# Two groups of bf16 matmuls with unread results at TensorE's beginning

### What is the reference?

```
for l in range(3):
    scores = leaky(si[:, :, None] + sj[:, None, :] + attn_b[l])      # si, sj: x @ attn_w halves
    attn = softmax(where(mask, scores, -inf))
    agg = einsum('bij,bjd->bid', attn, x)                            # "mixing"
    h = layernorm(x + agg, g1[l], beta1[l])
    ff = gelu(h @ W1[l] + b1[l]) @ W2[l] + b2[l]
    x = layernorm(h + ff, g2[l], beta2[l])
x = layernorm(x0 + x)
x = layernorm(x + gat(x, adj))                                       # one graph attention layer
```

### What was edited?

A helper issues n matmuls of bf16 operands, 128x128 stationary and 512 columns moving, that write `ff[:, 0:2]`; nothing reads what they write. It is called twice in slot -1: 16 matmuls between `mixing` and `pair_spread`, and 5 between `z_turn` and `next_half`. No wait or signal is added.

```diff
+                def keep_busy(n):
+                    for _ in range(n):
+                        pe.matmul(ff[:, 0:2].rearrange("p t d -> p (t d)"), ident_b[:], m01[:, :, :].rearrange(
+                            "p t n -> p (t n)"), start=True, stop=True)
+
                 if j.q == -1:
                     probs_turn()
                     mixing()
+                    keep_busy(16)
                     pair_spread()
                     z_turn()
+                    keep_busy(5)
                     next_half()
                     continue
```

### What did one profiled run look like?

The page is one execution under the profiler, slowest core; times in us unless marked ns, Lnnn a source line. Parts: engine busy times, 40 slices in busy tenths (PEclk is TensorE's granted clock), DMA queues, the critical chain, the costliest instruction groups (busy, mean ns, idle before and its releaser), DMA issues.

```text
span 1383.4 us, 25952 instructions
## 1 busy us (share of the span) xinstructions
PE 1338.4 (97%) x8965; PEld 1170.2 (85%) x8965; DVE 1067.0 (77%) x3419; ACT 1045.5 (76%) x1709; POOL 682.8 (49%) x585
## 2 busy tenths in 40 slices
PE   3999999999999999999999999999999999999986
PEld 1888888888888888887888888888888888888885
DVE  6888767778786877877878696887878778687674
ACT  3788777787687877876788787877877787787765
POOL 3243543554563364445644454364645545464654
PEclk9999999999999999999999999999999999999998
DMA  8210001021101000021210101011120000002011
GB/s 278 81 47 9 9 16 28 9 70 51 36 12 32 9 28 9 13 85 43 62 32 5 32 12 32 9 47 43 54 74 8 28 17 10 26 13 70 1 40 65
DMA packets 61872, 53.21 MB, mean 38 GB/s; under 512 B 19720, under 2 KB 59948, under 8 KB 61740
## 3 DMA queue, kind: packets, MB, share of 16 engines
q1 hardware_dynamic: 61740, 51.54, 12.9%
HBM read 30.56 MB, written 8.39 MB: 28 GB/s over the span
## 4 chain that ended last, share of the span: by engine, by line
PE 92%; DVE 2%; POOL 2%; DMA 1%; issue 1%; ACT 1%; SPq 0%; ACTq 0%; DVEq 0%; POOLq 0%
PE ff L954 13%; PE ff L958 13%; PE ff L956 13%; PE hid L944 13%; PE hid L946 12%; PE hid L945 12%; PE big L1137 4%; PE side L1088 3%; PE big L1148 3%; PE big L1049 2%; PE side L1160 1%; DMA xb<-in_x_dram 1%; PE side L1118 1%; PE ff L1088 1%; DVE unread L1380 1%
## 5 line engine op out<-in xcount | busy, mean ns | idle before, releaser
L645 ACT ACTIVATE gh<-hid,cols 128x512 fp32r<-128x512 f32 x384 | 264.9, 690 | 258.1 <-PE hid L946 251.4
L954 PE MATMUL ff<-w2h,gh 128*128 128x256 f32 x1536 | 442.7, 288 | 4.4 <-DVE gl L1406 4.4
L958 PE MATMUL ff<-w2h,gl 128*128 128x256 f32 x1536 | 435.2, 283 | 0.0
L956 PE MATMUL ff<-w2l,gh 128*128 128x256 f32 x1536 | 433.4, 282 | 0.0
L1406 DVE TENSOR_TENSOR gl<-hid,gh 128x512 fp32r<-128x512 f32 x336 | 230.2, 686 | 111.3 <-ACT hid L646 111.0
L944 PE MATMUL hid<-hth,w1h 128*128 128x512 f32 x768 | 311.6, 406 | 2.8 <-DVE htl L1633 2.8
L954 PEld LDWEIGHTS ff<-w2h,gh 128*128 128x128 f32 x1536 | 290.3, 189 | 26.5 <-DVE gl L1406 14.1
L946 PE MATMUL hid<-hth,w1l 128*128 128x512 f32 x768 | 303.6, 395 | 0.0
L945 PE MATMUL hid<-htl,w1h 128*128 128x512 f32 x768 | 303.3, 395 | 0.0
L956 PEld LDWEIGHTS ff<-w2l,gh 128*128 128x128 f32 x1536 | 290.4, 189 | 6.3
L958 PEld LDWEIGHTS ff<-w2h,gl 128*128 128x128 f32 x1536 | 289.9, 189 | 0.0
(11 more groups left out here) (128 smaller groups left out, 2213.1 us busy)
## 6 DMA issues: line engine op xcount, KB each, us to landing
xs<-xb SPq DMA_DIRECT2D x96, 128.0 KB, 2.4
u<-in_x_dram SPq DMA_DIRECT2D x16, 512.0 KB, 4.9
xb<-in_x_dram SPq DMA_DIRECT2D x15, 512.0 KB, 3.9
out_dram<-u SPq DMA_DIRECT2D x12, 512.0 KB, 3.2
u<-in_L_gnn_W_dram SPq DMA_DIRECT2D x3, 1024.0 KB, 6.7
wh<-in_L_gnn_W_dram SPq DMA_DIRECT2D x3, 1024.0 KB, 7.7
adj_a<-in_adj_dram SPq DMA_DIRECT2D x16, 128.0 KB, 4.3
adj_t<-in_adj_dram SPq DMA_DIRECT2D x16, 128.0 KB, 2.3
```

Source lines behind the costliest of these rows:

```text
L645: act.activation(gh[:, m % 4], hid[:, m % 2], ACT.Gelu, bias=cols[:, c:c + 1])
L954: pe.matmul(ff[:, t], gh[:, m % 4, n], w2h[:, l, m], start=(m == 0 and t % 2 == 0), stop=False, skip_group_check=True)
L956: pe.matmul(ff[:, t], gh[:, m % 4, n], w2l[:, l, m], start=False, stop=False, skip_group_check=True)
L958: a = pe.matmul(ff[:, t], gl[:, m % 4, n], w2h[:, l, m], start=False, stop=(m == M - 1), skip_group_check=True)
```

### What were the times without the change?

| | before |
|---|---|
| median of 3 runs | 1385.39 us |
| lowest, highest | 1382.59, 1385.51 us |
| profiled execution: time, span | 1385.21, 1383.4 us |
| TensorE busy | 1338.4 us, 97% |
| VectorE, ScalarE, GpSimd busy | 77%, 76%, 49% |
| TensorE's share of the chain that ended last | 92% |
| granted clock, whole span | 0.995 |

### What happened to the run time?

About level: a run takes 0.16% less time than it did.

| | before | after |
|---|---|---|
| median | 1384.64 us (16 runs) | 1382.04 us (16 runs) |
| lowest, highest | 1382.19, 1387.17 us | 1379.26, 1384.99 us |
| ratio | | 0.9984, 95% interval 0.9977 to 0.9992 |
| profiled execution: time, span | 1385.21, 1383.4 us | 1382.23, 1380.4 us |
| TensorE busy | 1338.4 us | 1342.0 us |

The change takes 2.6 us off the median. The ratio, with its interval, stands for 2.2 us, 1.1 to 3.2 us.

A forecast was written before the change was run, and what follows sets the result against it. The prediction took TensorE to bound the kernel from about 37 us on, so only the beginning could move: 1385.4 - 1.1 = 1384.3 us, range 1381.6 to 1386.3 us.

The forecast's parts named there:

- forecast gain of 1.1 us: Beginning: score spread and turning, 3.14 us slow, take 1.7 us fast and end at 27.6 instead of 28.74 us.
- the beginning ran at half pace: TensorE at the beginning: eight turning matmuls take 1.91 us against 1.03 us later, so 1.2 GHz was inferred.
- the first group would raise it: In the 6.17 us wait from 19.43 us: twelve matmuls at 0.457 us, four at 0.25 us, ending 0.3 us late.
- the earlier turning would bring the attention probabilities: Turning releases GpSimd's multiplies, then the weight split and softmax sums of job 1; all expected 1.1 us earlier.
- the MLP matmuls did not matter: Twelve MLP matmuls from 31.53 us gain more if fast, but TensorE would then only wait longer for job 1's probabilities.
- the second group costs nothing: The second group lies in TensorE's 2.78 us wait and adds no time.
- TensorE bounds the kernel from about 37 us on: The change can only move the beginning, and what it moves there carries to the end once.
- The sum held one term: Whole kernel: 1385.4 - 1.1 = 1384.3 us, the only term being the earlier end of the turning at the beginning.

### Why was the prediction right in its direction and short in its size?

The forecast was 1384.3 us, 1.1 us below the 1385.4 us known of before. The kernel takes 1382.04 us, 2.6 us less than before measured beside it (1384.64 us), within the range given (1381.6 to 1386.3 us) and within 0.2% of before. Of the 2.3 us between forecast and measurement 0.8 us is that the three runs known of before stood above the median of sixteen. The forecast gain of 1.1 us lies at the edge of what the interval of the ratio leaves (1.1 to 3.2 us).

**Main cause.** Two things make the kernel shorter: the higher pace at the beginning, worth 1.4 us in four of five profiles, and a fetch of TensorE's program that no longer falls into a load of x near 640 us. The late x there had cost 3.0 us in one profile of the kernel before (1.5 us of waiting and 1.5 us of low clock behind it) and 0.4 us in the other. The pace was forecast, the fetch was not.

The first group of 16 matmuls raises TensorE's pace from the lower level (1.2 GHz) to the upper one (2.4 GHz) before the score spread and the turning of rows. Those two end 1.4 us earlier, counted from the first turning of the attention (they end at 27.69 us against 28.74 us, and the first turning of the attention comes 0.4 us later). GpSimd's multiplies start earlier, leave less overlap with VectorE's weight split (3.24 us, before 4.50 us), and the attention of job 1 comes 1.4 us earlier counted so. With the first group alone the kernel took 1380.46 us, 0.9970 of before (0.9958 to 0.9982); with the second alone 1384.95 us, 1.0000 of before. With 21 matmuls of one column in their place, which leave the pace low and move the fetch in the same way, it took 1382.93 us, 0.9994 of before (0.9985 to 1.0003), so the gain of the 16 is not the fetch alone. From the first turning of the attention to the second turning of rows TensorE needs 32.9 us in four of five profiles with the first group and 34.3 us in three of the five without it. So the beginning is worth 1.4 us, where the MLP matmuls behind it end in time.

**Point by point.**

- That the beginning ran at half pace and that the first group would raise it: right. The group took 5.69 us and not the 6.5 us of the forecast: ten matmuls started 0.43 us apart and the last six 0.22 us apart, where twelve at 0.457 us and four at 0.25 us were forecast. It ended 0.56 us before the scores came, and not 0.3 us after, and this 0.3 us is what 1.1 us lacks to 1.4 us.
- That the earlier turning would bring the attention probabilities of the second group of graphs (job 1) 1.1 us earlier: right, 36.57 to 35.55 us in the profiles, though by a path with a step that was not seen. VectorE's subtraction of the maximum took 1.86 us instead of 0.42 us, as GpSimd's multiply was already running when it began, and the first MLP matmul started hardly earlier (31.76 us, before 31.53 us; 0.2 us earlier counted from the first turning of the attention).
- That the MLP matmuls did not matter, since TensorE would only wait longer for the probabilities: this held only where they ended in time. In the changed kernel's profile the clock was at 0.50 from 30.8 to 37.6 us, after TensorE had been idle from 28.8 us on, and the twelve matmuls ended at 37 us, behind the probabilities, which were there at 36.2 us. There the beginning gained 0.4 us and not 1.4 us. The second group, meant for this wait by its place, did not hold the clock with 5 matmuls; with 16 it did, and TensorE then waited 1.40 us for the probabilities instead. The forecast that the second group costs nothing held; it also brought nothing.
- That TensorE bounds the kernel from about 37 us on, so that the change could only move the beginning: this is the step that failed. The sum held one term, and a second one lies at 640 us. The change adds 21 matmuls with their weight loads, 42 instructions, and TensorE's program is fetched in blocks of 16 KB through the DMA engines that also load x. In two profiles of the kernel before the block came 1.2 and 2.9 us after the issue of x for group 9, and x landed after 4.3 and 5.4 us, in the five other profiles with this load after 3.9 to 4.0 us. TensorE, which waits 1.0 to 1.2 us there when x is in time, waited 1.48 and 2.49 us, and in the second case its clock stood at 0.50 for the 3.1 us from 648.4 us on. With the change the block comes 1.5 us before the issue. In the two profiled executions this place made the whole difference of 3.0 us.
- The size of this second term over many executions: the kernel with 21 matmuls of one column took 1382.93 us beside 1383.87 us for the kernel before, 0.9 us less. With the loads of x after the first four groups left out, the kernel before and the changed one took 1381.55 and 1380.58 us, a difference of 1.0 us instead of 2.6 us, 1.6 us less.

What is shown and what is not: that the 42 instructions move the fetch off the load, and what a late x costs in two executions, is shown. That the fetch is what makes x late rests on the timing: the four slowest of 84 such loads are the four with a fetch 1.2 to 2.9 us after their issue. That it makes 0.9 to 1.6 us of the 2.6 us of the medians is the reading of the two comparisons above, and their intervals do not settle it. The beginning's 1.4 us and this term stand near the measured 2.6 us, but a third place may have a part: from the last turning of rows to the end the profiles took 81.3 to 85.6 us, by how long the clock stood at 0.50 there (10.9 to 20.4 us), 81.3 to 84.3 us in the five with the first group and 81.4 to 85.6 us in the five without it. Five profiles on each side do not tell this from chance.

The Trainium skill, page "SBUF — State Buffer", section "Who interferes with whom", says that VectorE and GpSimd share a pair of ports under an exclusive lock, which a VectorE instruction with two SBUF inputs takes part in while GpSimd reads SBUF. The traces agree: the subtraction (two such inputs) took 1.86 us when GpSimd's multiply was already running and 0.42 us when it began first. Of the weight split and the multiply that started 0.02 us apart, one took its 2.3 to 2.4 us and the other 4.5 to 4.6 us, in one profile VectorE and in another GpSimd; GpSimd's recorded start was the earlier one both times, so the starts do not tell which was served first.

### What carries over to other kernels?

Where TensorE's clock is at its lower level in front of a chain that sets the end, matmuls that nobody reads can be worth their issue, as the 16 here were. In front of work that another arrival bounds, as the 5 alone were, they made the wait longer (2.69 us), and the clock fell behind it. A change of a few instructions at the beginning can move time hundreds of microseconds later through the fetches of the program, so compare the starts of a repeated instruction one by one over the whole span before giving the gain to the place that was edited. Look at the unedited end as well: here it alone varied by 4.3 us between profiles. Where a load is needed just in time, look at what else the DMA engines carry in that microsecond.

### What did the runs show of the hardware?

- The granted clock column reads 1.00 from the start of the kernel, while matmuls of 512 columns start 0.43 us apart, the lower of the two levels (1.2 GHz); it reads 0.50 only after a later fall. At the beginning the level has to be read from the distances of the matmuls.
- The place of the rise varies between executions of the same instructions: in the kernel before the twelve first MLP matmuls were all slow in one profile, and in the second one the first two were fast and the last one was. The Trainium skill, page "TensorE: Matmul & The Clock Gate", Part 1, says that the number of slow matmuls differs from run to run of the same kernel; the two profiles agree.
- Of 84 loads of x of 512 KB (seven profiles) 78 landed after 3.7 to 4.0 us. The others took 5.4, 4.4, 4.3, 4.3, 4.1 and 4.1 us. In the four slowest a 16 KB block of program was fetched 1.2 to 2.9 us after the issue, in one of the 4.1 us loads 3.5 us after it, and in the other none was near; none of the 78 had a fetch 1.2 to 2.9 us after its issue. All four slowest are of the kernel without added matmuls.
